# Inverse transform of layer 2 in row and column groups, with its sums on TensorE

### What is the reference?

```python
def _gn(v, G=32, eps=1e-5):              # statistics of groups of two channels
    ...
def _L2_conv_ref(x, weights_real, weights_imag, modes, schmidt_rank):
    ...
    x_ft = jnp.fft.fftn(x, axes=(1, 2))[:, :modes, :modes, :]
    weights = weights_real + 1j * weights_imag
    out_ft = jnp.einsum('bknc,mncos->bkmos', x_ft, weights)
    out_modes = out_ft.sum(axis=-1) / float(np.sqrt(schmidt_rank))
    full = full.at[:, :modes, :modes, :].set(out_modes)
    out = jnp.fft.ifftn(full, axes=(1, 2))
    return out.real
...
x = x + _L2_conv_ref(_gn(x), L2_conv_weights_real, L2_conv_weights_imag, 16, 4)
x = x + _L3_conv_ref(_gn(x), ...)
```

### What was edited?

Layer 2 calls a function of its own, in place of the one that it shared with layer 0. The 64 channels are split in four quarters, one for each group of 32 partitions: modes and matrices are loaded four times, once for each group. The first product computes the quarters by four 32-row by 32-column matmuls, and a bank is copied with all 128 partitions, by VectorE and ScalarE in turn. The second product uses one group of rows for each bank, and VectorE adds two banks in one instruction. The sums of values and of squares are matmuls with a 128x32 matrix that is 1/32 everywhere, in four column groups that accumulate in PSUM over the image; VectorE reduces them once for each image. GpSimd has no part any more. Modes of the next image are loaded in the fourth strip. The warming matmuls at the start of an image and the fills of padding are gone. (The diff is cut.)

```diff
+def inverse_modes2(nc, B, zd, ky_mat, kx_mat, res, out_nat, stats):
+    kr, nk2 = zd.shape[1], zd.shape[2]
+    RG = P // kr
+    CG = C // RG
+    WC = 32
+    NP = W // WC
+    CH = WC * C
+    NQ = CG // 2
+    NPW = RG
+    NFQ = NP * NPW
+    HELD = 6
...
+        zx = m.sb("zx", [P, nk2, 2, C])
+        v = m.sb("v", [P, W, CG])
+        km, kxm = m.sb("km", [P, W]), m.sb("kxm", [P, H])
+        xr = m.sb("xr", [P, 2, 2, CH])
+        xo = m.sb("xo", [P, 2, 2 * CH])
+        sq = m.sb("sq", [P, 2 * CH])
+        tot = m.sb("tot", [P, 2, C])
+        ones, share = m.sb("ones", [P, P]), m.sb("share", [P, 32])
+        stp = m.sb("stp", [P, 6, C // 2])
+        so = m.sb("so", [P, 2, C // 2, 2])
+        fp = m.ps("fp", [P, 6, 512])
+        sums = m.ps("sums", [P, 2, 512])
+        tp = fp[:, 5, 0:2 * C]
...
+                def modes(b):
+                    for g in range(RG):
+                        sp.dma_start(zx[g * kr:(g + 1) * kr, :, :, :].rearrange("p k q o -> p (k q o)"),
+                                     zd[bass.ds(b, 1)].rearrange("a p k q o -> (a p) (k q o)")).then_inc(s_z, 16)
+                def body(b, more):
+                    for wc in range(NP):
+                        if more and wc == 3:
+                            sp.wait_ge(s_vp, b * NQ + NQ + 1)
+                            modes(b + 1)
+                        sp.wait_ge(s_fused, b * NFQ + wc * NPW + HELD - NPW)
+                        sp.dma_start(xr[:, wc % 2, :, :],
+                                     res[bass.ds(b, 1), :, wc * WC:(wc + 1) * WC, :]
+                                     .rearrange("a (r p) w c -> p (a r) (w c)", p=P)).then_inc(s_x[wc % 2], 16)
+                modes(0)
...
+            @block.tensor
+            def _(pe):
+                pe.sem_inc(s_vp, 1)
+                pe.wait_ge(s_const, 32 * RG)
+                pe.wait_ge(s_ones, 3)
+                def group_sums(b):
+                    pe.wait_ge(s_tot, b + 1)
+                    nc.tensor.matmul(tp, ones[:, :], tot[:, :, :].rearrange("p a c -> p (a c)"),
+                                     start=True, stop=True).then_inc(s_tp, 1)
+                def column_sums(a, t, wc, done):
+                    for s in range(2):
+                        for g in range(4):
+                            n = s * 4 + g
+                            last = nc.tensor.matmul(sums[g * 32:(g + 1) * 32, a, :], share[:, :], t[:, n * 512:(n + 1) * 512],
+                                                    start=(wc == 0 and s == 0), stop=(wc == NP - 1 and s == 1))
+                    last.then_inc(done, 1)
+                def value_sums(b, wc):
+                    pe.wait_ge(s_fused, b * NFQ + (wc + 1) * NPW + HELD)
+                    pe.sem_inc(s_pe, 1)
+                    column_sums(0, xo[:, wc % 2, :], wc, s_sumx)
+                def square_sums(b, wc):
+                    pe.wait_ge(s_sq, b * NP + wc + 1)
+                    column_sums(1, sq[:, :], wc, s_sum)
+                def body(b, first):
+                    pe.wait_ge(s_z, (b + 1) * (16 * RG))
+                    if not first:
+                        pe.wait_ge(s_fused, b * NFQ + HELD)
+                        pe.sem_inc(s_pe, 1)
+                    zv = zx[:, :, :, :].rearrange("p k q o -> p (k q) o")
+                    for n in range(NQ):
+                        pe.wait_ge(s_vused[n % 2], b * (NQ // 2) + n // 2 + 1)
+                        pe.sem_inc(s_pe, 1)
+                        for k in range(2):
+                            for g in range(RG):
+                                rows = slice(g * kr, (g + 1) * kr)
+                                last = nc.tensor.matmul(fp[rows, n % 4, k * W:(k + 1) * W], zv[rows, :, g * CG + 2 * n + k],
+                                                        km[rows, :], start=True, stop=True)
+                        last.then_inc(s_vp, 1)
+                        if n == 2 and not first:
+                            value_sums(b - 1, NP - 1)
+                            square_sums(b - 1, NP - 1)
+                    if not first:
+                        group_sums(b - 1)
+                    for j in range(2):
+                        pe.wait_ge(s_vused[j], b * (NQ // 2) + NQ // 2 + 2)
+                    for wc in range(NP):
+                        for u in range(NPW):
+                            n = wc * NPW + u
+                            r, half = u // 2, u % 2
+                            if n == 2 and not first:
+                                pe.wait_ge(s_var, b)
+                            pe.wait_ge(s_fused, b * NFQ + n + HELD - 2)
+                            pe.sem_inc(s_pe, 1)
+                            for h in range(2):
+                                g = 2 * half + h
+                                rows = slice(g * kr, (g + 1) * kr)
+                                last = nc.tensor.matmul(fp[:, n % 3 * 2 + h, :], kxm[rows, r * P:(r + 1) * P],
+                                                        v[rows, wc * WC:(wc + 1) * WC, :].rearrange("p w c -> p (w c)"),
+                                                        start=True, stop=True)
+                            last.then_inc(s_f, 1)
+                            if wc and u == 1:
+                                value_sums(b, wc - 1)
+                        if wc:
+                            square_sums(b, wc - 1)
+                def finish(b):
+                    value_sums(b, NP - 1)
+                    square_sums(b, NP - 1)
+                    group_sums(b)
+                for_images(pe, body, finish)
...
+            def evict(n):
+                src = fp[:, n % 4, :].rearrange("p (k w) -> p w k", k=2)
+                return v[:, :, 2 * n:2 * n + 2], src
...
+                def totals(b):
+                    dve.wait_ge(s_sumx, b * NP + NP + 1)
+                    dve.wait_ge(s_sum, b * NP + NP + 1)
+                    nc.vector.reduce_sum(tot[:, :, :], sums[:, :, :].rearrange("p a (n c) -> p a c n", c=C), axis=AX.X).then_inc(s_tot, 1)
+                def body(b, first):
+                    for n in range(0, NQ, 2):
+                        dve.wait_ge(s_vp, b * NQ + n + 2)
+                        nc.vector.tensor_copy(*evict(n)).then_inc(s_vused[0], 1)
+                        if n == 4 and not first:
+                            totals(b - 1)
+                    if not first:
+                        finish(b - 1)
+                    for wc in range(NP):
+                        j = wc % 2
+                        dve.wait_ge(s_x[j], b * (8 * NP) + 16 * (wc // 2) + 16)
+                        dve.wait_ge(s_store[j], (b * (NP // 2) + wc // 2 + 1) * 16)
+                        if wc >= 2 or not first:
+                            dve.wait_ge(s_sumx, b * NP + wc)
+                            dve.wait_ge(s_sq, b * NP + wc - 1)
+                        for u in range(NPW):
+                            n = wc * NPW + u
+                            r, half = u // 2, u % 2
+                            dve.wait_ge(s_f, b * NFQ + n + 1)
+                            cs = slice(half * 2 * CG, (half + 1) * 2 * CG)
+                            o = xo[:, j, r * CH:(r + 1) * CH].rearrange("p (w c) -> p w c", c=C)[:, :, cs]
+                            x = xr[:, j, r, :].rearrange("p (w c) -> p w c", c=C)[:, :, cs]
+                            nc.vector.tensor_tensor(o.rearrange("p w (h c) -> p h w c", h=2),
+                                                    fp[:, n % 3 * 2:n % 3 * 2 + 2, :].rearrange("p h (w c) -> p h w c", c=CG),
+                                                    x.rearrange("p w (h c) -> p h w c", h=2), ALU.add).then_inc(s_fused, 1)
...
+                    for n in range(1, NQ, 2):
+                        act.wait_ge(s_vp, b * NQ + n + 2)
+                        dst, src = evict(n)
+                        nc.scalar.activation(dst, src, ACT.Copy).then_inc(s_vused[1], 1)
+                    if not first:
+                        finish(b - 1)
+                    for wc in range(NP):
+                        j = wc % 2
+                        act.wait_ge(s_fused, b * NFQ + (wc + 1) * NPW + HELD)
+                        act.dma_start(out_nat[bass.ds(b, 1), :, wc * WC:(wc + 1) * WC, :].rearrange("a (r p) w c -> p (a r) (w c)", p=P),
+                                      xo[:, j, :].rearrange("p (r n) -> p r n", r=2)).then_inc(s_store[j], 16)
+                        act.wait_ge(s_sum, b * NP + wc + 1)
+                        nc.scalar.activation(sq[:, :], xo[:, j, :], ACT.Square).then_inc(s_sq, 1)
...
-    inverse_modes(nc, "i2", B, zd2, ins["ky2"], ins["kx2"], x2, x3, None, None, stats3, None, None)
+    inverse_modes2(nc, B, zd2, ins["ky2"], ins["kx2"], x2, x3, stats3)
```

More of the change, by code:

```diff
@@ L2196, in _, with for_images, finish, ending @@
                     act.wait_ge(s_store[q], 16 * B)
+def inverse_modes2(nc, B, zd, ky_mat, kx_mat, res, out_nat, stats):
[9 more added lines that the diff above has]
+    HELD = 6
+    with ExitStack() as ctx:
```

(86 more changed lines are left out.)

### What did one profiled run look like?

The page is one execution under the profiler, slowest core; times in us unless marked ns, Lnnn a source line. Parts: engine busy times, 40 slices in busy tenths (PEclk is TensorE's granted clock), DMA queues, the critical chain, the costliest instruction groups (busy, mean ns, idle before and its releaser), DMA issues. The chain is left out here.

```text
span 17314.9 us, 298406 instructions
## 1 busy us (share of the span) xinstructions
PE 11319.6 (65%) x106498; PEld 8501.8 (49%) x106498; DVE 10538.2 (61%) x20160; ACT 7801.7 (45%) x13586; POOL 5542.3 (32%) x3307
## 2 busy tenths in 40 slices
PE   8795555999999997999999898666649600000002
PEld 3593333777777776888888887233324200000001
DVE  3115556777777775666666232267726699777773
ACT  5212323777777774555555223523445311444441
POOL 0003333555555551111111453034423399100001
PEclk9657877999999999999999999989879855555555
DMA  6665554111111111110000999765554455100007
GB/s 262 162 128 180 165 184 141 39 42 39 41 40 39 42 39 44 44 59 40 40 40 40 320 363 339 266 218 220 221 215 101 113 197 200 38 11 11 11 11 273
DMA packets 1260011, 2153.75 MB, mean 124 GB/s; under 512 B 95122, under 2 KB 938018, under 8 KB 1168418
## 3 DMA queue, kind: packets, MB, share of 16 engines
q1 hardware_dynamic: 872834, 1631.54, 28.7%
q10 hardware_dynamic: 365344, 446.77, 7.9%
q0 software_dynamic: 20608, 58.22, 1.1%
HBM read 1346.21 MB, written 790.14 MB: 123 GB/s over the span
## 5 line engine op out<-in xcount | busy, mean ns | idle before, releaser
L1008 POOL TENSOR_TENSOR la_s<-la_s,la_mx 128x512 f32<-128x512 f32 x2048 | 2093.1, 1043 | 1563.9 <-DVE la_mx L967 1563.6
L2162 PE MATMUL fp_tp<-fp_idn,fp_f 128*128 128x128 f32 x512 | 89.5, 350 | 3514.6 <-DMA fp_f<-ft 3497.1
L2162 PEld LDWEIGHTS fp_tp<-fp_idn,fp_f 128*128 128x128 f32 x512 | 81.2, 186 | 3523.4 <-issue 3307.1
L559 PE MATMUL i_fp<-i_v,i_kxm 128*128 128x512 f32 x2048 | 1084.3, 691 | 675.6 <-DVE i_xo L621 412.7
L1047 ACT ACTIVATE la_et<-la_pt 128x512 f32<-128x512 f32 x2048 | 1120.2, 598 | 821.3 <-PE la_pt L879 821.3
L879 PE MATMUL la_pt<-la_idn,la_s 128*128 128x128 f32 x8192 | 1171.0, 288 | 285.5 <-issue 185.1
L2034 ACT ACTIVATE cs_junk<-cs_num 8x256 f32<-8x256 f32 x1024 | 425.9, 416 | 1863.2 <-DVE cs_num L2097 1629.7
L967 DVE TENSOR_REDUCE la_mx<-la_s 128x16 f32<-128x1024 f32 x1024 | 1243.1, 1214 | 17.7
L657 POOL TENSOR_TENSOR i_acc<-i_acc,i_xo 128x4096 f32<-128x4096 f32 x112 | 993.7, 8872 | 718.5 <-DVE i_xo L621 457.6
L959 DVE TENSOR_TENSOR la_s<-la_ps,la_post 128x2048 f32<-128x2048 f32 x512 | 1168.0, 2281 | 29.6 <-PE la_ps L865 29.3
L695 ACT ACTIVATE i_sq<-i_xo 128x4096 f32<-128x4096 f32 x128 | 463.0, 3617 | 1478.6 <-DVE i_part L604 691.3
(11 more groups left out here) (245 smaller groups left out, 28454.2 us busy)
## 6 DMA issues: line engine op xcount, KB each, us to landing
f_xt<-in_x SPq DMA_DIRECT2D x128, 1024.0 KB, 8.0
i_xr<-in_x SPq DMA_DIRECT2D x64, 2048.0 KB, 8.2
x<-pj_o SPq DMA_DIRECT2D x64, 2048.0 KB, 10.1
f_xt<-x SPq DMA_DIRECT2D x128, 1024.0 KB, 13.9
i_xr<-x SPq DMA_DIRECT2D x64, 2048.0 KB, 12.0
x<-i_xo ACTq DMA_DIRECT2D x64, 2048.0 KB, 12.7
cs_xt<-x SPq DMA_DIRECT2D x96, 1024.0 KB, 6.8
out<-cs_xt SPq DMA_DIRECT2D x96, 1024.0 KB, 4.8
```

The source lines that it names most:

```text
L559: nc.tensor.matmul(fp[n % 4][:, :], kxm[:, r * P:(r + 1) * P], v[:, w0:w0 + WIN, :].rearrange("p w c -> p (w c)"), start=True, stop=True). ...
L1008: nc.gpsimd.tensor_tensor(sv, sv, mb, ALU.subtract).then_inc(s_sub, 1)
```

### What were the times without the change?

| what | before |
|---|---|
| median of 3 runs | 17322.93 us |
| profiled execution: time, span | 17317.6 us, 17314.9 us |
| busy share of the whole span: PE, DVE, ACT, POOL | 65%, 61%, 45%, 32% |
| mean DMA rate over the span | 124 GB/s |
| layer 2's inverse, from its first fill to its last statistics' store | 11377.24 to 12620.28 us |
| its first addition of image 0, and of image 1 | 11441.3, 11591.97 us |
| end of the strips of image 0 (reduction of acc begins) | 11554.90 us |
| a strip's load issued to landed, and store | 12.0, 12.7 us |

### Did it help?

Run time went down by 3.0%.

The kernel takes 16810.15 us (median of 4 runs, 16804.66 to 16820.21) against 17324.53 us; the ratio is 0.9704, with a 95% interval of 0.9687 to 0.9721. That is 514 us less.

What follows compares the result with a forecast made beforehand. Transfers were taken to bound each strip at 11.3 us; seven images of 103 us, 8 strips of 11.3, 25 us start and 14 us end made about 850 us, 395 less than 1245. Forecast 16,930 us, range 16,870 to 17,010.

Steps and rivals of the forecast that it cites:

- The strips: Layer 2's inverse transform: VectorE's additions and 7.1 us reduction set a 14.2 us strip; afterwards transfers would, at 11.3 us.
- 114 us of strips and 37 us between images: Layer 2's inverse transform before the change: about 151 us an image, eight strips of 14.2 us plus the gap.
- what an image costs after the change: Layer 2's inverse transform: strips bound by transfers plus a gap of about 12 us, about 103 us an image.
- a margin without a row behind it: Transfers of a strip after the change: 10.7 us by the quotient, taken as 11.3 us.
- The prediction's own quotient: Transfers of a strip: 4.19 MB at 220/0.56 = 393 GB/s, giving 10.7 us.
- The 12 us that no transfer fills: Between images after the change: 8 full-height evictions on two engines, last squares, sums and statistics, about 12 us.
- The last image: End of layer 2's inverse transform: charged as 8 strips of 11.3 us, beside seven images of 103 us.
- 2 us the start: Start of layer 2's inverse transform: 25 us, without GpSimd's fills and the warming matmuls.
- the end was 14 us as forecast: End of layer 2's inverse transform: a term of 14 us in the sum of about 850 us.
- The other side: Layer 2's inverse transform: grouped matmuls do not overlap, 193 us an image, kernel about 17,650 us; chance of slower 0.03.
- TensorE's products: Transform's own matmuls in each strip: four row groups overlap, so about 3.5 us a strip.
- TensorE's clock: TensorE in the changed stage: a clock at its lower level would cost only part of the gain.

### Why was the prediction wrong, and what the change brought?

**The main cause of the gain, right in kind.** The change closes most of the stretch between two images in which no transfer runs. From the last addition of an image to the first of the next it was 54.8 us and is 15.4 us on average, and DMA's idle part of it fell from some 50 us to about 8 us. That is 39 of the 58.6 us that an image gained. Rows of the kernel before show what a gap was made of:

```profile
11690.61 7.10 DVE L604 TENSOR_REDUCE i_part<-i_sq 128x64 f32<-128x4096 f32 x1
...
11697.75 3.62 ACT L695 ACTIVATE i_sq<-i_xo 128x4096 f32<-128x4096 f32 x1 [10.05 <-DVE i_part L604]
...
11701.51 5.30 PE L544 MATMUL i_vp<-i_ones 128*32 128x128 f32 x32 [11.54 <-ACT i_sq L695]
...
11706.65 1.89 PE L546 MATMUL i_vp<-i_km,i_zx 128*32 128x256 f32 x8
...
11743.08 0.29 DVE L580 TENSOR_REDUCE i_stp<-i_tp 128x64 f32<-128x128 f32 x1 [26.80 <-PE i_tp L526]
```

One after the other these are 7.1 us of waiting for the reduction of the strip before last, 3.6 us of squares, 5.3 us of warming matmuls, 36 us of modes (32 copies of 1.04 us, ScalarE's and TensorE's turns interlocked), and 3 us of statistics. After the change the modes' matmuls take 3.3 + 4.5 us, with 3.6 us of the last strip's sums between them. VectorE and ScalarE copy in turn, and a copy begins every 0.86 us:

```profile
11755.50 4.54 PE L2322 MATMUL i_fp<-i_km,i_zx 32*32 32x256 f32 x80
11756.66 0.60 ACT L2451 ACTIVATE i_v<-i_fp 128x512 f32<-128x512 f32 x1 [3.70 <-PE i_fp L2322]
11757.53 0.69 DVE L2403 COPY i_v<-i_fp 128x512 f32<-128x512 f32 x1 [4.75 <-PE i_fp L2322]
...
11758.39 0.61 ACT L2451 ACTIVATE i_v<-i_fp 128x512 f32<-128x512 f32 x1 [1.12 <-PE i_fp L2322]
```

Two runs undo parts of this. With the copies made 32 partitions high again, 32 an image on ScalarE alone, the kernel took 16,929 us and not 16,810, and the gap was 27.2 us: 11.8 us of the 39 hang on the height and the second engine together. With the reductions of the squares put back on VectorE the kernel took 16,920 us, and the gap was 22.7 us: 7.3 us are theirs. The rest is read from rows, and no run shows it by itself: some 14 us (32 times 1.04 - 0.59) go with the other order in which such a low copy writes, and 5.3 us with the warming matmuls. If the four add up, they are 38 of the 39 us. The page "TensorEngine Tiling (Array Packing)" of the Trainium skill, section Performance Considerations, advises to use both ScalarE and VectorE for emptying PSUM. This case points the same way: the 8 copies of 0.60 or 0.69 us are shared by the two, where ScalarE alone was busy for 19 us an image with the low ones. But it shows the second engine only together with the height.

**The strips, right in kind, and the smaller part.** The prediction said that VectorE with its reductions set a strip, and that the transfers would set it afterwards. The strips of an image went from 95.9 us to 76.2 us. With the reduction of the squares put back, VectorE was hardly idle between strips, at 11.6 us each, and the strips of an image took 83.1 us. With half of each strip's load left out, a quarter of its bytes, and every engine's work unchanged, the kernel took 16,720 us and the strips 66.0 us. The sums alone would not have reached 76.2 us: in the kernel before with only its sums moved to TensorE, TensorE was full at 10.97 us a strip, the strips took 80.2 us, and the kernel 17,137 us. The row groups for the second product, which take TensorE down to 8.4 us a strip (2 times 1.92 us of sums and 4 times 1.13 us of products), were not tried without the rest, nor were additions over two banks.

**Where the gain was placed.** The prediction split an image of before into 114 us of strips and 37 us between images. It took the start of VectorE's reduction of acc, GpSimd's sums, for the end of the strips; the last addition ends 17.7 us earlier. So it saw the gain half in the strips (24 us an image) and half in the gap (25 us), where 20 and 39 us were measured.

**The step that failed: what an image costs after the change.** The prediction gave the transfers of a strip 11.3 us, eight of them 90.4 us, put 12 us between images in which nothing moves beside them, and called it 103 us. Measured are 92.1 us: about 84 us in which transfers run and about 8 us idle. The largest part of the miss is a margin without a row behind it. The prediction's own quotient, 4.19 MB at 393 GB/s, gives 10.7 us, and it took 11.3; over 64 strips that is 40 us. The 10.7 us would have been nearly right, by luck. The rate was some 5% too low, 393 GB/s where 34.6 MB in 84 us are 412. But of these 34.6 MB 1.05 MB are the modes, which the change loads four times, and the sum left them out. The 393 GB/s were a mean rate divided by a mean share, and it is not the idle third of the stage that makes them low: the same quotient over strips alone (11600 to 11690 us, 328 GB/s at a share of 0.84) is 390, and over the strips of the kernel before with its sums on TensorE (387 GB/s at a share of 0.98) it is 395. Why these are lower than after the change is open. After the change rows with a share of 1.00 and above have 413 GB/s over 49 us and 418 to 433 GB/s in stretches of 3 to 5 us. The page "DMA: Bandwidth & Descriptors" of the Trainium skill, section Specifications, gives 435 GB/s as the fabric's ceiling; the 433 GB/s of the row from 11742 to 11747 us stay just below it.

**The rest of the miss.** The 12 us that no transfer fills were 8 us; seven times that is 28 us. That a gap beyond this is paid, as the prediction has it, holds: 24 matmuls more in each of seven gaps, 10.2 us at full clock, brought the kernel to 16,873 us, 67 us more in the stage. The last image was charged as if its transfers began with its strips. Its eight strips took 72.3 us (12039.4 to 12111.7), since the first two are already loaded when they begin, and the last one's store lies behind them: 13 us less than eight times 10.7. Some 4 us are the rounding from 102.4 to 103, 2 us the start, and 9 us what is left of the transfers (85.4 us for an image and not 84, seven times); the end was 14 us as forecast. Together that is 96 us, where the stage missed by 850 - 755 = 95 us. The other 25 us between 16,930 and 16,810 us lie in stages that the change does not touch.

**The other side did not come.** The slower case had matmuls in row and column groups run one by one, with 193 us an image. In the trace 16 records of sums take 1.92 us, so eight matmuls of 512 columns in four column groups cost 0.24 us each, where 128x128 ones on the whole array follow each other every 0.86 us, and eight modes' matmuls of 256 columns take 0.91 us together (80 records, or 40 matmuls, in 4.54 us). Only the two row groups of a unit overlap less well: 1.13 us for two matmuls that would be 1.7 us one after the other, so TensorE's products are 4.5 us a strip and not 3.5. TensorE's clock did fall to the lower level, 1.2 GHz, now and then: the granted clock was 0.54 from 11747 to 11750 us. The changed kernel's timeline on TensorE shows what came before such a fall, and what the sums of a strip then took, 3.50 us in place of 1.92:

```profile
12068.81 2.08 PE L2344 MATMUL i_fp<-i_v,i_kxm 32*128 32x512 f32 x4 [3.54 <-DVE i_xo L2424]
12070.82 3.50 PE L2296 MATMUL i_sums<-i_sq,i_share 128*32 128x512 f32 x16
```

It had waited 3.54 us for VectorE. What the clock costs was not measured by itself; DMA stayed at full share beside it.

### What carries over to other kernels?

Before summing the steps of a stage, split its period into the part in which transfers run and the part in which they don't; here two thirds of the gain came from the second, and one look at DMA's share in slices of 5 us shows it. Keep a margin out of the terms of a sum, or write it down as one term: 0.6 us a strip became 40 us of the miss. A rate from a mean over a mean share was 5% too low here, and the row of before with a share of 1.00, 426 GB/s over 4 us, 3% too high; it is worth taking both. And reckon gaps against the transfers that are still outstanding when they begin: 13 us were free here, and what came beyond was paid nearly in full.

### What did the runs show of the hardware that was not expected?

- ScalarE's copy of a bank with 32 partitions by 512 elements to SBUF took 1.04 us where each channel's 256 columns were written one channel after the other, 256 bytes apart, and 0.59 us where two channels were written side by side, the pairs 64 bytes apart. Order and distance were not tried apart. The height cost nothing: 128 partitions in the second order took 0.60 us.
- Four column groups of 128x32 took 1.92 us together for eight float32 matmuls of 512 columns, where four of 128x128 on the whole array took 3.70 us. Two row groups of 32x128 in two banks took 1.13 us for two matmuls of 512 columns, where two of 128x128 take 1.7 us one after the other.
- A reduction of 128x4096 elements to 128x64 takes 7.1 us on VectorE; TensorE does the same for the squares of a strip in 1.92 us.
- Loads and stores together ran at 413 GB/s over 49 us (11693 to 11742 us), at a share of 1.00.
